# Flamingo-style gated blocks on 8 cores: contexts kept in SBUF, context transposes between tiles, one DMA transpose per tile

## The edit

The normalised contexts get buffers of their own, so that the raw rows stay in SBUF and the four reload transfers go. The transposes of the second context (X) are placed in steps 3, 4 and 6 and its statistics and normalisation are spread over steps 0 to 5. `x_split` casts the high half in one piece with a semaphore of its own, and the transposes of the rows are issued earlier, those marked `SP_MID` between the wait for the high half of a tile and the wait for its low half. The two halves of the probabilities stand side by side in one buffer (`halved`) and are turned by one DMA transpose. Left out below: names of semaphores, fills of padding, and the norm buffer in one further loop.

```diff
@@ -102,17 +102,18 @@
 
 first(0, ("fold", 2))
 first(1, ("Q", 0, 1))
-last(1, ("fold", 3))
-first(2, ("W", 0))
-for _k in range(3):
-    first(3 + _k, ("X", 1, _k))
-last(3, ("W", 1))
-last(5, ("fold", 4))
-first(6, ("Q", 1, 0))
-last(6, ("fold", 5))
-first(7, ("fold", 6))
+first(2, ("fold", 3))
+first(3, ("X", 1, 0))
+last(3, ("W", 0))
+first(4, ("X", 1, 1))
+last(4, ("W", 1))
+first(5, ("Q", 1, 0))
+first(6, ("X", 1, 2))
+last(6, ("fold", 4))
+first(7, ("fold", 5))
 first(8, ("Q", 1, 1))
-first(9, ("fold", 7))
+first(9, ("fold", 6))
+last(9, ("fold", 7))
 for _n, _g in ((8, 15), (9, 23), (10, 25), (11, 27)):
     first(_g, ("fold", _n))
 for _b, _q in ((0, (14, 16, 21)), (1, (22, 24, 26))):
...
@@ -175,25 +176,25 @@
 
 WPIECES = 3 * E
 POOL_WORK = [[] for _ in range(NT)]
-for _k in range(len(CHUNKS)):
-    POOL_WORK[_k] += [("ctx_norm", _k)]
-for _j, _v in ((2, (10, 11)), (3, (17, 18))):
-    for _k in range(2):
-        POOL_WORK[_v[_k]].append(("x_split", _j, _k))
+for _k, _g in enumerate((1, 3, 5)):
+    POOL_WORK[_g] += [("ctx_norm", _k)]
+for _j, _g in ((2, 10), (3, 17)):
+    POOL_WORK[_g] += [("x_split", _j, 0), ("x_split", _j, 1)]
+    POOL_WORK[_g + 1] += [("x_split", _j, 2)]
 for _n, _g in enumerate([g for g in range(12, NT) if g not in (17, 18)][:WPIECES]):
     POOL_WORK[_g].append(("w_split", _n))
 
 
 SP_WORK = [[] for _ in range(NT)]
+SP_MID = [[] for _ in range(NT)]
 SP_WORK[0] += [("turn_back", 0, 0), ("turn_back", 0, 1)]
-SP_WORK[6] += [("turn_back", 1, 0)]
+SP_MID[6] += [("turn_back", 1, 0)]
 SP_WORK[7] += [("turn_back", 1, 1)]
-for _j, _g in ((2, 11), (3, 20)):
-    for _k in range(2):
-        SP_WORK[_g + _k] += [("turn_rows", _j, _k)]
+SP_MID[9] += [("turn_rows", 2, 0)]
+SP_WORK[10] += [("turn_rows", 2, 1)]
+SP_MID[17] += [("turn_rows", 3, 0)]
+SP_MID[19] += [("turn_rows", 3, 1)]
 ACT_WORK = [[] for _ in range(NT)]
-ACT_WORK[2] += [("again", 0)]
-ACT_WORK[12] += [("again", 1)]
 for _n, _g in enumerate([g for g in range(12, NT) if g not in (17, 18)][:WPIECES]):
     ACT_WORK[_g - 2].append(("weights", _n))
 
...
@@ -237,7 +238,9 @@
         xqT = sb("xqT", [P, B * NQ])
         space = sb("space", [P, 4 * E * 3 * FF // 4])
         first_raw = sb("first_raw", [P, 4 * FT * NQ])
-        raw = [w[:, 0:KT * C].rearrange("p (t c) -> p t c", c=C) for w in (first_raw, space)]
+        CW = KT * C
+        raw, norm = ([w.rearrange("p (t c) -> p t c", c=C) for w in pair] for pair in (
+            (first_raw[:, 0:CW], space[:, E * 3 * FF - CW:E * 3 * FF]), (space[:, CW:2 * CW], space[:, 0:CW])))
         Xhi = sb("Xhi", [P, B, KT + 1, C], F16)
         Xlo = sb("Xlo", [P, B, KT + 1, C], F16)
         XThi = sb("XThi", [P, B, KW], F16)
...
@@ -246,9 +249,8 @@
         QThi = sb("QThi", [P, B, QW], F16)
         QTlo = sb("QTlo", [P, B, QW], F16)
         prob = sb("prob", [P, 2, KW])
-        Phi = sb("Phi", [P, 2, KW], F16)
-        Plo = sb("Plo", [P, 2, KW], F16)
-        pt_first = sb("pt_first", [P, 2, 2, KW], F16)
+        halved = sb("halved", [P, 2, 2 * KW], F16)
+        pt_first = sb("pt_first", [P, 2, 2 * KW], F16)
         ZT = sb("ZT", [P, QW])
         shifted = ZT[:, 0:B * NQ].rearrange("p (b q) -> p b q", b=B)
         Amat = sb("Amat", [P, sum(HEADS), C])
...
@@ -281,8 +283,8 @@
         gt = sb("gt", [P, 4])
         lat_shift = sb("lat_shift", [P, 1])
         wraw = sb("wraw", [P, 48, C])
-        pt_third = wraw[:, 0:16, :].rearrange("p n c -> p (n c)").bitcast(F16)[:, 0:2 * KW].rearrange("p (h k) -> p h k", h=2)
-        PThi, PTlo = ([pt_first[:, n, w, :] for n in range(2)] + [pt_third[:, w, :]] for w in range(2))
+        pt_third = wraw[:, 0:16, :].rearrange("p n c -> p (n c)").bitcast(F16)[:, 0:2 * KW]
+        PT = [pt_first[:, 0, :], pt_first[:, 1, :], pt_third]
         wstage = wraw[:, 16:32, :].rearrange("p (n f) c -> p n (f c)", n=4)
         wsm = sb("wsm", [P, 5, C])
         wrT = sb("wrT", [P, E])
...
@@ -383,8 +385,8 @@
             def turn_rows(j, part):
 
                 b = JOBS[j].batch
+                sp.wait_ge(S[("x_hi", "x_lo")[part]], j - 1)
                 if part == 0:
-                    sp.wait_ge(S["x_rows"], j - 1)
                     sp.wait_ge(S["score_ready"], PART[JOBS[b].first + JOBS[b].T])
                 rows, cols = ((Xhi, XThi), (Xlo, XTlo))[part]
                 out = cols[:, b, 0:KT * P].rearrange("p (t q) -> p t q", q=P)
...
@@ -397,10 +399,12 @@
                     sp.wait_ge(S["v_ready"], n - SLOTS + 1)
                 elif n == 2:
                     sp.wait_ge(S["piece_done"], PIECE["fold", 3] + 1)
-                for rows, cols, ready, name in ((Phi, PThi, "hi_ready", "pt_hi"), (Plo, PTlo, "lo_ready", "pt_lo")):
-                    sp.wait_ge(S[ready], n + 1)
-                    out = cols[slot][:, 0:kts * r].rearrange("p (t q) -> p t q", q=r)
-                    sp.dma_start_transpose(out, rows[:r, h, 0:kts * P]).then_inc(S[f"{name}{slot}"], 16)
+                sp.wait_ge(S["hi_ready"], n + 1)
+                for kind, *args in SP_MID[n]:
+                    turns[kind](*args)
+                sp.wait_ge(S["lo_ready"], n + 1)
+                out = PT[slot][:, 0:2 * kts * r].rearrange("p (t q) -> p t q", q=r)
+                sp.dma_start_transpose(out, halved[:r, h, 0:2 * kts * P]).then_inc(S[f"pt{slot}"], 16)
 
             turns = {f.__name__: f for f in (turn_back, turn_rows)}
             for n in range(NT):
...
@@ -451,10 +456,10 @@
 
             def ctx_norm(k):
                 lo, hi = CHUNKS[k]
-                rows = raw[1][:, lo:hi, :]
+                rows = norm[1][:, lo:hi, :]
                 ctx_power(len(CHUNKS) + k, lo, hi)
                 pool.wait_ge(S["ctx_rstd"], len(CHUNKS) + k + 1)
-                plink(g_.tensor_tensor(rows, rows, mv[:, lo:hi, 0:1].to_broadcast([P, hi - lo, C]), ALU.subtract))
+                plink(g_.tensor_tensor(rows, raw[1][:, lo:hi, :], mv[:, lo:hi, 0:1].to_broadcast([P, hi - lo, C]), ALU.subtract))
                 g_.tensor_tensor(rows, rows, rstd_k[:, lo:hi].unsqueeze(2).to_broadcast([P, hi - lo, C]),
                                  ALU.mult).then_inc(S["normed_b1"], 1)
 
...
@@ -465,13 +470,15 @@
 
             def x_split(j, k):
                 b = JOBS[j].batch
-                tiles = slice(k * KT // 2, (k + 1) * KT // 2)
-                pool.wait_ge(S[f"again_{b}"], 32)
-                pool.wait_ge(S["v_ready"], JOBS[b].first + JOBS[b].T)
-                plink(g_.tensor_copy(Xhi[:, b, tiles, :], raw[0][:, tiles, :]))
-                last = g_.tensor_tensor(Xlo[:, b, tiles, :], raw[0][:, tiles, :], Xhi[:, b, tiles, :], ALU.subtract)
-                if k:
-                    last.then_inc(S["x_rows"], 1)
+                if k == 0:
+                    pool.wait_ge(S["v_ready"], JOBS[b].first + JOBS[b].T)
+                    g_.tensor_copy(Xhi[:, b, 0:KT, :], raw[b]).then_inc(S["x_hi"], 1)
+                    pool.wait_ge(S["x_hi"], j - 1)
+                    return
+                tiles = slice((k - 1) * KT // 2, k * KT // 2)
+                last = g_.tensor_tensor(Xlo[:, b, tiles, :], raw[b][:, tiles, :], Xhi[:, b, tiles, :], ALU.subtract)
+                if k == 2:
+                    last.then_inc(S["x_lo"], 1)
 
             def w_split(n):
                 e, k, s = n // 3, n % 3, n % 4
...
@@ -545,7 +552,7 @@
 
             def turn_context(out, b, k):
                 for s in range(GROUP):
-                    last = tr(out[:, s * P:(s + 1) * P], raw[b][:, k * GROUP + s, :], ident[:, :])
+                    last = tr(out[:, s * P:(s + 1) * P], norm[b][:, k * GROUP + s, :], ident[:, :])
                 return last
 
             def keep_clock(n):
...
@@ -628,14 +635,13 @@
                 if t == 0 and job.lat:
                     pe.wait_ge(S[f"rows_turned{b}"], 32)
                 elif t == 0:
-                    pe.wait_ge(S["x_rows"], job.index - 1)
-                for name in ("pt_hi", "pt_lo"):
-                    pe.wait_ge(S[f"{name}{n % SLOTS}"], 16 * (n // SLOTS + 1))
+                    pe.wait_ge(S["x_lo"], job.index - 1)
+                pe.wait_ge(S[f"pt{n % SLOTS}"], 16 * (n // SLOTS + 1))
                 out = zbank[:, 0:r]
                 for kt in range(job.KT):
                     final = kt == job.KT - 1
                     k = job.last if final else P
-                    ph, pl = (w[n % SLOTS][:k, kt * r:(kt + 1) * r] for w in (PThi, PTlo))
+                    ph, pl = (PT[n % SLOTS][:k, c * r:(c + 1) * r] for c in (kt, job.KT + kt))
                     mm(out, Xhi[:k, b, kt, :], ph, start=(kt == 0), stop=False)
                     mm(out, Xhi[:k, b, kt, :], pl, start=False, stop=False)
                     last = mm(out, Xlo[:k, b, kt, :], ph, start=False, stop=final)
...
@@ -797,15 +803,6 @@
                     last = fn(ZT[:, t * P:t * P + r], zbank[:, 0:r], ACT.Copy, scale=1.0 / PSCALE)
                 last.then_inc(S["zt_done"], 1)
 
-            def again(b):
-
-                if b == 0:
```

(41 more changed lines are left out.)

## The program it belongs to

```python
x = x + tanh(g_xattn[0]) * L0_xattn(ctx_1024, layernorm(x), ...)
x = x + tanh(g_ffn[0]) * L0_ffn(layernorm(x), ...)
x = x + tanh(g_xattn[1]) * L1_xattn(layernorm(x), ctx_1024, ...)
x = x + tanh(g_ffn[1]) * L1_ffn(layernorm(x), ...)

def L0_xattn(x, latents, ...):          # 8 heads of 64; x is the context (1444 rows), latents 100 rows
    xn, ln = layernorm(x, ln_m_w, ln_m_b), layernorm(latents, ln_l_w, ln_l_b)
    q, kv = ln @ Wq, concatenate([xn, ln], axis=-2) @ Wkv
    attn = softmax(einsum('bhid,bhjd->bhij', q * scale, k))
    return (attn @ v) @ Wout

def L1_xattn(x, context, ...):          # 16 heads of 64; keys are the 1444 raw context rows
    sim = einsum('bihd,bjhd->bhij', x @ Wq.T, context @ Wk.T) * SCALE
    return (softmax(sim) @ (context @ Wv.T)) @ Wo.T + bo

def L1_ffn(s, ...):                     # 8 experts, the best 2 of each token, d_ff 512
    h = rmsnorm(s @ W_in.T, in_norm_w); gates = softmax of the top 2 of h @ Wr.T
    out = sum_e gates[e] * rmsnorm((silu(h @ Wg[e].T) * (h @ Wu[e].T)) @ Wd[e].T)
    return rmsnorm(out, out_norm_w) @ W_out.T
```

## Baseline

| | before |
|---|---|
| median of 3 runs (range) | 296.31 us (294.76 to 297.89) |
| the profiled execution | 296.25 us |
| span of its slowest core, core 3 (all cores 289.1 to 294.5) | 294.5 us |
| TensorE matmul busy | 251.6 us (85%) |
| VectorE busy | 218.9 us (74%) |
| ScalarE busy | 185.2 us (63%) |
| GpSimd busy | 124.7 us (42%) |
| DMA queue q1 (SyncE's), share of 16 engines | 74.7%, 38.96 MB |
| DMA queue q10 (ScalarE's), share of 16 engines | 12.9%, 8.30 MB |
| mean granted TensorE clock, core 3 | 0.953 |

### Profiler output for the unedited kernel

The page is one execution under the profiler, slowest core; times in us unless marked ns, Lnnn a source line. Parts: engine busy times, 40 slices in busy tenths (PEclk is TensorE's granted clock), DMA queues, the critical chain, the costliest instruction groups (busy, mean ns, idle before and its releaser), DMA issues.

```text
span 294.5 us, 7120 instructions; the slowest of 8 cores (289.1 to 294.5 us)
## 1 busy us (share of the span) xinstructions
PE 251.6 (85%) x2838; PEld 196.6 (67%) x2838; DVE 218.9 (74%) x423; ACT 185.2 (63%) x329; POOL 124.7 (42%) x153
## 2 busy tenths in 40 slices
PE   7594879999997309997998979999798898899994
PEld 7473458777876206774866757768566577899893
DVE  3677899878898405698977764696889995549994
ACT  1547577877875323776676855766566778347683
POOL 5414440000459060266787432673599070014443
PEclk9788699999999958999999989999999999999999
DMA  7999798989999998679999999789999999400000
GB/s 166 311 310 176 122 211 136 175 165 152 180 213 135 174 174 156 121 113 255 126 248 227 210 210 202 153 160 217 195 233 218 163 199 181 68 2 2 3 3 14
DMA packets 139898, 47.70 MB, mean 162 GB/s; under 512 B 134942, under 2 KB 135514, under 8 KB 139738
## 3 DMA queue, kind: packets, MB, share of 16 engines
q1 hardware_dynamic: 135594, 38.96, 74.7%
q10 hardware_dynamic: 4272, 8.30, 12.9%
HBM read 13.56 MB, written 0.10 MB: 46 GB/s over the span
## 4 chain that ended last, share of the span: by engine, by line
PE 38%; DVE 22%; issue 14%; DMA 13%; ACT 7%; POOL 3%; SPq 1%; ACTq 0%; POOLq 0%; DVEq 0%
DMA pt_first<-Plo 10%; DVE Plo L1051 8%; PE banks L639 5%; PE banks L617 5%; PE banks L641 4%; PE banks L640 4%; PE banks L619 4%; PE banks L618 4%; PE banks L543 3%; DMA first_raw<-in_ctx_main 3%; PE banks L574 3%; PE banks L583 2%; DVE mx L1076 2%; DVE first_raw L1118 2%; POOL xrstd L445 1%
## 5 line engine op out<-in xcount | busy, mean ns | idle before, releaser
L826 ACT ACTIVATE Phi<-prob,rinv 128x1444 f16<-128x1444 f32 (+3 forms) x40 | 61.2, 1529 | 26.2 <-DVE rinv L1064 15.5
L842 ACT ACTIVATE prob<-banks,negm 128x772 f32<-128x772 f32 (+3 forms) x54 | 63.2, 1172 | 20.6 <-DVE negm L1078 12.8
L1051 DVE SCALAR_TENSOR_TENSOR Plo<-prob,rinv,Phi 128x1444 f16<-128x1444 f32 (+3 forms) x40 | 74.5, 1862 | 1.5 <-DMA pt_first<-Plo 1.4
L1078 DVE TENSOR_REDUCE negm<-banks 128x1 f32<-128x1444 f32 (+1 forms) x26 | 43.1, 1658 | 34.7 <-PE banks L619 34.6
L639 PE MATMUL banks<-pt_first,Xhi 128*128 128x128 f16 (+3 forms) x334 | 57.3, 218 | 6.5 <-DMA pt_first<-Plo 6.4
L617 PE MATMUL banks<-XThi,QThi 128*128 128x512 f16 (+4 forms) x134 | 48.7, 363 | 14.3 <-issue 12.2
L640 PE MATMUL banks<-pt_first,Xhi 128*128 128x128 f16 (+3 forms) x334 | 57.0, 217 | 0.0
L641 PE MATMUL banks<-pt_first,Xlo 128*128 128x128 f16 (+3 forms) x334 | 56.9, 217 | 0.0
L619 PE MATMUL banks<-XThi,QTlo 128*128 128x512 f16 (+4 forms) x134 | 48.1, 359 | 0.0
L618 PE MATMUL banks<-XTlo,QThi 128*128 128x512 f16 (+4 forms) x134 | 48.1, 359 | 0.0
L639 PEld LDWEIGHTS banks<-pt_first,Xhi 128*128 128x128 f16 (+1 forms) x334 | 32.5, 99 | 11.6 <-issue 5.8
(11 more groups left out here) (154 smaller groups left out, 545.7 us busy)
## 6 DMA issues: line engine op xcount, KB each, us to landing
wraw<-in_experts ACTq DMA_DIRECT2D x24, 256.0 KB, 4.1
wraw<-in_folds SPq DMA_DIRECT2D x1, 2048.0 KB, 14.1
first_raw<-in_ctx_main ACTq DMA_DIRECT2D x2, 704.0 KB
wraw<-in_folds SPq DMA_DIRECT2D x2, 512.0 KB, 9.3
rest_params<-in_rest_params SPq DMA_DIRECT2D x1, 708.0 KB, 16.4
space<-in_ctx_main SPq DMA_DIRECT2D x1, 704.0 KB
first_raw<-in_ctx_main ACTq DMA_DIRECT2D x2, 256.0 KB, 6.1
pt_first<-Phi SPq DMA_TRANSPOSE x27, 4.3
```

What stands on the lines that cost most here:

```text
L826: fn(Phi[:r, h, 0:keys], prob[:r, h, 0:keys], ACT.Copy, scale=rinv[:r, h:h + 1]).then_inc(S["hi_ready"], 1)
L842: fn(prob[:r, h, key:key + width], flat[:r, base:base + width], ACT.Exp, bias=negm[:r, h:h + 1], accum_out=lsum[:r, h, part:part + 1]).the ...
L1051: v.scalar_tensor_tensor(out=Plo[:r, h, cols], in0=prob[:r, h, cols], scalar=rinv[:r, h:h + 1], in1=Phi[:r, h, cols], op0=ALU.mult, op1=AL ...
L1078: v.reduce_max(negm[:r, h:h + 1], scores, AX.X, negate=True).then_inc(S["negm_ready"], 1)
```

## Timing with the edit

The kernel now needs 3.9% more time.

| | before | after |
|---|---|---|
| median (range), 4 runs | 297.1 us (294.76 to 307.02) | 308.02 us (307.15 to 308.7) |
| ratio after to before, 95% interval | | 1.039 (1.032 to 1.047): slower |
| span of the profiled core | 294.5 us | 305.4 us |
| TensorE matmul busy | 251.6 us (85%) | 258.0 us (84%) |
| TensorE idle ahead of the value matmuls, waiting for a landed transpose | 7.7 us | 26.4 us |

SyncE's queue moves the same bytes (38.96 MB) and 1.48 MB of reloads are gone, yet the kernel is some 11 us slower. The ratio compares fast executions alone and so leaves out the slow one of 307.02 us. The first rows are the page after the change: the groups of the earlier trace rows (line, engine, output<-input, count | busy us, mean ns | idle before and its releaser), with the values and scores on TensorE, and the DMA issue (median us to landing).

A forecast was written before the change was run, and what follows sets the result against it. TensorE was taken to set the pace until the third job, where it waits 12.23 us. From 296.3 us, 13.9 us saved at that gap and 4 us lost to the joined transpose gave about 286.5 us, range 279 to 297.

The forecast's parts named there:

- The gap: Before the third job's first score matmul: the 12.23 us wait and about 1.7 us of slow matmuls go, up to 13.9 us.
- The moved context work: Context transposes of the second batch, moved between early tiles: at most 1 us more.
- The cost of the joined transpose: One transpose of both halves, in the tile loop: 0.1 us lost for each of 40 tiles, 4 us.
- The landing time: Transfer of both halves together in the tile loop: estimated at 6 to 6.5 us, against 4.4 us for one half.
- The pace it was held against: Tile loop: a step lasts 5.4 us (92.63 to 98.04), two steps 10.8 us.
- The room: Time left for the transfer in two steps, after the split's 1.53 + 1.86 us and about 1 us between: some 6.4 us.
- The loop through the buffer: Split and transpose: the high half of tile n+2 waits until all of tile n has landed; the loop comes close to the pace.
- The prediction's rival: Tile loop: joined transpose lands in 8.8 us, loop 13.2 us per two tiles, 298 us; slower by over 1%: chance 0.13.

## Afterwards

### Why the prediction was wrong

The prediction forecast 286.5 us, faster, in a range of 279 to 297, and the kernel took 308.02, slower than before by 3.9% (3.2 to 4.7%).

**The main cause: with one transpose for both halves, the high half is sent only once the low half exists.** Two kernels that differ only in this moment took 284.7 us (high half sent when it is ready) and 305.9 us (both sent after the low half). Joining the two into one instruction on top of it came to 308.0, which is not to be told apart from 305.9, as they ran on different chips. Put on the old kernel alone, the joined transpose brought it to 317.9 us, where the old kernel took 288.9 on the same chip; taken out of the new one, it left 283.9 us. Timed side by side with the kernel before, the ratio is 1.039 with the joined transpose and 0.974 with the halves sent apart, some 19 us between them.

**The gap: the wait went as forecast, its worth is not confirmed in full.** The prediction said that a wait of 12.23 us ahead of the third job and the slow matmuls behind it, 13.9 us together, would go. The wait is gone. With the halves turned separately and all the rest of the change in place, tile 14 came 13.6 us sooner after tile 0 (79.7 instead of 93.3 us) on the slowest cores of the two traces, and 10.9 us sooner by the median of the eight cores. Timed against the kernel before on the same chip, that kernel gained 5.0 us (283.9 against one execution of 288.9), and its variant with a common release 7.1 (284.7 against 291.8). Which part of the difference the chips make is open. With the joined transpose 4.5 us of the gain up to tile 14 were lost again (83.6 against 79.1). ScalarE waited ahead of the high halves there (10.7 us between 80 and 110 us), but that isn't the cause: with a third buffer these waits went and tile 14 came no sooner (83.8). TensorE waited 4.9 us for landed transposes in that stretch then, and 1.9 with the halves apart; whether this makes the 4.5 us was not isolated.

**The moved context work: no loss seen.** With everything but the joined transpose, layer 1 takes 131.2 us against 129.5 and the tail 47.4 against 47.3 on the slowest cores, and less than before by the median of the cores (129.1 against 129.7, 47.2 against 47.3). The move was not timed by itself.

**The cost of the joined transpose: the step that failed.** The prediction put it at 0.1 us per tile, 4 us in all. By the median of the cores the kernel with everything but the joined transpose has 129.1 us in layer 1, and the changed kernel 145.6: 0.66 us per tile, and over the whole span 23 us instead of 4 (19 by the ratios above). Two terms of the estimate were off, the landing and the pace, and one path was left out.

**The landing time.** The prediction estimated 6 to 6.5 us to land and 6.4 us of room. It lands in 7.2 us by the median and in 9.7 at worst, against 4.4 for one half, and its issue takes 3.8 us where one half takes 1.5 to 1.8. The Trainium skill, "DMA: Bandwidth & Descriptors", section "Latency and other measured facts", gives a DMA transpose 261 GB/s with a non-contiguous middle dimension and about 350 to 400 in the contiguous case; the second half of 128 by 1536 fp16 values, 0.39 MB, would by an estimate from it need 1.0 to 1.5 us more. The trace has 2.8 us more, and the measurement decides.

**The pace it was held against.** The room was worked out from one step of 5.4 us in layer 0. Layer 1, where 26 of the 40 tiles are, ran at 5.18 us per tile. The loop through the buffer, two tiles long, is there as the prediction had it: in layer 1 of the changed kernel it has, on average, 1.50 us for the high half, 0.59 until the low half, 1.96 for it, 0.19 until the issue, 7.38 to land and 0.15 until the next high half, 11.77 us for two tiles, and the layer ran at 5.84 us per tile. In 20 of 24 turns the high half started 0.07 us after the landing. Over 25 tiles the slower pace is 16.6 us. The prediction's rival had a loop of 13.2 us, 8.8 to land and 298 us: the right mechanism, with a landing longer than the one measured and half of its cost taken as hidden.

**One bound taken for the only one.** The prediction looked at the reuse of the buffer alone. Giving the joined transpose a third buffer took away ScalarE's wait for it and brought the kernel to 298.65 us, 9.4 of the 24 us; in layer 1 it gave back 9.0 of 16.5 us, before tile 14 nothing. TensorE still waited 20.0 us for landed transposes ahead of its values, as against 9.1 with the halves apart. There the way from the end of a tile's scores to the landing of its transpose (17.2 us on average in layer 1) was longer than the three steps (17.0) behind which TensorE takes the values; with the halves apart it was 14.9 against 15.9. And making the high half of the next user wait for both halves, with the halves sent separately, cost nothing that shows (284.7 against 283.9 us). So the release is harmless by itself, and what costs is the late landing, felt at two places: at the reuse of the buffer by ScalarE and at the values on TensorE.

**What TensorE lost.** In layer 1 its idle time rose from 10.4 to 23.2 us, and the same matmuls took 3.7 us more at a granted clock of 0.95 instead of 0.99. Its wait for transposes, over the whole span, was 7.7 us before and 26.4 after. The DMA engines weren't busier: their share fell from 1.04 to 0.93 in that stretch. The Trainium skill, "DMA: Bandwidth & Descriptors", section "Rules for kernel authors", says to issue a DMA early, compute, and wait for it late; the runs here agree, with 21.2 us for 40 tiles between early and late. The same section advises coalescing small transfers, with 64 KB as its measure of small; a half is six times that, and joining the halves brought no gain here.

### What to carry to other kernels

When two transfers are joined, ask first what the earlier one was hiding behind: joining makes the first wait for the second's data, and here its cost came with that delay, and no cost of having one instruction instead of two could be told. Write down every loop that the landing closes, through the shared buffer (produce, transfer, release) and through the engine that uses the data, with the landing time of the larger transfer, and hold each against the pace of the stage in which most of the tiles are. A gain in one place and a larger loss in another show in the total only as their difference, so time the parts separately, on the same chip where a few microseconds matter.

### What had not been expected

A transpose twice as large held SyncE's queue for 3.8 us by the median instead of 1.5 to 1.8, and took 7.2 us instead of 4.4 to land, though the DMA engines' share in layer 1 was lower (0.93 against 1.04). With the halves sent separately and one release for both, ScalarE waited 27.0 us in all at that release and the kernel stayed at 284.7 us: what a wait costs isn't its length but whether the work behind it was needed by then.
